# A deformable convolution's table with two rows per entry instead of four corners, read two neighbouring entries at a time

### What does this kernel compute?

```python
def _L1_conv_ref(x, w_off, b_off, w_d, b_d, w1, b1, g1, beta1, w2, b2, g2, beta2):
    def deform_conv3x3(x, offset, w, b):
        ...
        py = y0[None, None] + ky[None, :, None, None] + off[:, :, 0]
        px = x0[None, None] + kx[None, :, None, None] + off[:, :, 1]
        y_lo = jnp.floor(py)
        x_lo = jnp.floor(px)
        ly = (py - y_lo)[:, None]
        lx = (px - x_lo)[:, None]
        ...
        v00 = gather(y_lo, x_lo)
        v01 = gather(y_lo, x_lo + 1)
        v10 = gather(y_lo + 1, x_lo)
        v11 = gather(y_lo + 1, x_lo + 1)
        sampled = v00 * (1 - ly) * (1 - lx) + v01 * (1 - ly) * lx + v10 * ly * (1 - lx) + v11 * ly * lx
        out = jnp.einsum('bckhw,ock->bohw', sampled, w.reshape(w.shape[0], C, K * K))
        return out + b[None, :, None, None]
    offset = conv3x3(x, w_off, b_off)
    d_out = deform_conv3x3(x, offset, w_d, b_d)
    out = jax.nn.relu(batchnorm(conv3x3(x, w1, b1), g1, beta1))
    out = batchnorm(conv3x3(out, w2, b2), g2, beta2)
    return jax.nn.relu(d_out + out)

x = x + _L1_conv_ref(_gn(x), ...)      # _gn: group normalization, 32 groups
```

### Which lines change?

An entry of the table holds two corners instead of four, the pixel at (y, x) and the one below it (1 KB). A gather starts at entry (y, x) and reads 2 KB, so it brings that entry and its right neighbour. Each image is stored twice instead of four times (four stores of 1 MB instead of eight), two entries of zeros are added behind the last image, and one border column fewer is zeroed. The source of the gather is viewed in rows of two entries, and the index counts elements, so VectorE multiplies it by 2 * C in the instruction that adds the image's base. The order of the weights of the corners follows the new order of the gathered data.

```diff
--- before.py
+++ after.py
@@ -1232,6 +1232,7 @@
 
 
 
+    d["columns"] = nc.dram_tensor("columns", (B * TW * TW + 2, 2, C), F32, kind="Internal").ap()
     with ExitStack() as ctx:
         def sb(name, shape, dt=F32):
             return ctx.enter_context(nc.sbuf_tensor(name, shape, dt))
@@ -1240,9 +1241,13 @@
             keep.append(nc.alloc_semaphore(name))
             return keep[-1]
 
+        def columns_of(n):
+            own = d["columns"][ds(n * TW * TW, TW * TW)]
+            return own.rearrange("(y x) k c -> y x k c", x=TW)
+
         g_avg, ident = sb("n_gavg", [C, C]), sb("n_ident", [C, C])
         w1, b1 = sb("n_w1", [C, K, C]), sb("n_b1", [C, 1])
-        zeros = sb("n_zeros", [TW, 4 * C])
+        zeros = sb("n_zeros", [TW, 2 * C])
         x1 = sb("n_x1", [C, 2, HW])
         h1 = sb("n_h1", [C, 2, H + 2, PADW])
         flat = sb("n_flat", [C, HW])
@@ -1448,16 +1453,18 @@
             pool.sem_inc(y1_stored, 2)
             pool.wait_ge(zero_s, 1)
             with pool.Fori(0, B) as n:
-                table = d["table"][ds(n, 1)].rearrange("a y x k c -> (a y) x (k c)")
+                table = columns_of(n).rearrange("y x k c -> y x (k c)")
                 for e in (0, TW - 2, TW - 1):
                     pool.dma_start(table[e], zeros[:]).then_inc(zero_st, 16)
+                for e in (0, TW - 1):
                     pool.dma_start(table[1:TW - 2, e], zeros[0:TW - 3]).then_inc(zero_st, 16)
 
                 y_rows = d["y1"][ds(n, 1)].rearrange("a c r w -> (a c) r w")
                 for r in (0, H + 1):
                     pool.dma_start(y_rows[0:64, r], zeros[0:64, 0:W]).then_inc(zero_st, 16)
                     pool.dma_start(y_rows[64:128, r], zeros[0:64, 0:W]).then_inc(zero_st, 16)
-            pool.wait_ge(zero_st, 16 * 10 * B)
+            pool.dma_start(d["columns"][B * TW * TW:].rearrange("e k c -> e (k c)"), zeros[0:2]).then_inc(zero_st, 16)
+            pool.wait_ge(zero_st, 16 * (9 * B + 1))
             with pool.Fori(0, B // 2) as i:
                 for j in range(2):
                     n = 2 * i + j
@@ -1469,17 +1476,16 @@
                     pool.sem_inc(spare, 1)
                     y_rows = d["y1"][ds(n, 1)].rearrange("a c r w -> (a c) (r w)")
                     pool.dma_start(y_rows[:, W:W + HW], y1[:, j].rearrange("p s n -> p (s n)")).then_inc(y1_st, 16)
-                    table = d["table"][ds(n, 1)].rearrange("a y x k c -> (a y) x k c")
+                    table = columns_of(n)
                     for y in range(2):
-                        for x in range(2):
-                            for r in range(2):
-                                rows = table[r + 1 - y:r + 1 - y + H].rearrange("(t q) x k c -> q x t k c", q=2)
-                                pool.dma_start(rows[0, 1 - x:1 - x + W, :, 2 * y + x], turned[r * W:(r + 1) * W, j]).then_inc(table_st, 16)
+                        for r in range(2):
+                            rows = table[r + 1 - y:r + 1 - y + H].rearrange("(t q) x k c -> q x t k c", q=2)
+                            pool.dma_start(rows[0, 1:1 + W, :, y], turned[r * W:(r + 1) * W, j]).then_inc(table_st, 16)
                     pool.wait_ge(h1_st, 16 * n + 16)
                     pool.sem_inc(h1_stored, 1)
                     pool.wait_ge(y1_st, 16 * n + 16)
                     pool.sem_inc(y1_stored, 1)
-                    pool.wait_ge(table_st, 128 * n + 128)
+                    pool.wait_ge(table_st, 64 * n + 64)
                     pool.sem_inc(turned_free, 1)
 
 
@@ -1722,7 +1728,7 @@
 
         @block.gpsimd
         def _(pool):
-            table = d["table"].rearrange("b y x k c -> (b y x) (k c)")
+            table = d["columns"].rearrange("(n x) k c -> n (x k c)", x=2)
 
             def gather(st, j, k):
                 g = (K * j + k) % GSLOTS
@@ -1731,7 +1737,7 @@
                 for t in range(TILES):
                     q = t * K + k
                     pool.indirect_dma_start(got[:, g, t], None, table,
-                                            bass.IndirectOffsetOnAxis(index[:, j, q:q + 1], 0)).then_inc(got_ld[g], 16)
+                                            bass.IndirectOffsetOnAxis(index[:, j, q:q + 1], 1)).then_inc(got_ld[g], 16)
 
             with pool.Fori(0, NST // 2) as i:
                 for j in range(2):
@@ -1782,12 +1788,12 @@
                 lk.link(nc.vector.tensor_tensor(frac[:], pos[:], whole[:], ALU.subtract))
                 lk.link(nc.vector.scalar_tensor_tensor(flat[:], whole[:, 0], float(TW), whole[:, 1], ALU.mult, ALU.add))
                 lk.wait()
-                lk.link(nc.vector.tensor_scalar(index[:, j], flat[:], base[:, ds(st, 1)], None, ALU.add))
+                lk.link(nc.vector.tensor_scalar(index[:, j], flat[:], base[:, ds(st, 1)], float(2 * C), ALU.add, ALU.mult))
                 lk.link(nc.vector.tensor_scalar(rest[:], frac[:], -1.0, 1.0, ALU.mult, ALU.add))
                 lk.wait()
                 for y, a in enumerate((rest, frac)):
                     for x, b in enumerate((rest, frac)):
-                        ins = nc.vector.tensor_tensor(wts[:, j, 2 * y + x], a[:, 0], b[:, 1], ALU.mult)
+                        ins = nc.vector.tensor_tensor(wts[:, j, 2 * x + y], a[:, 0], b[:, 1], ALU.mult)
                         if x == 1 or y == 1:
                             lk.link(ins)
                 lk.wait()
```

### What did one profiled run look like?

How to read it: one execution, slowest core, us unless ns; L and a number is a source line. 1 busy time by engine, 2 the same in 40 slices (tenths; PEclk the granted TensorE clock), 3 DMA queues, 4 the chain that set the end, 5 groups by cost and what they waited for, 6 DMA issues and landing times. The chain is left out here.

```text
span 8829.9 us, 204167 instructions
## 1 busy us (share of the span) xinstructions
PE 6908.3 (78%) x64497; PEld 4429.7 (50%) x64497; DVE 6562.5 (74%) x14322; ACT 4922.9 (56%) x9503; POOL 5299.2 (60%) x6423
## 2 busy tenths in 40 slices
PE   6799888888888888888888787477777777777770
PEld 2488666666666666666666566222222222222220
DVE  7677688887878888788888754477777777777773
ACT  3222288887778878788887621244444444444441
POOL 1100176776667676676767711377777777777770
PEclk8899899998899999999999898788888888888885
DMA  5322277777777777777877678777777777777778
GB/s 216 131 71 70 82 184 174 175 180 166 176 166 178 171 174 174 171 180 167 184 173 173 178 212 228 197 230 231 227 230 230 230 228 229 230 231 228 229 223 318
DMA packets 659704, 1687.62 MB, mean 191 GB/s; under 512 B 77879, under 2 KB 85815, under 8 KB 648511
## 3 DMA queue, kind: packets, MB, share of 16 engines
q1 hardware_dynamic: 404719, 819.38, 37.3%
q0 software_dynamic: 226384, 806.38, 30.9%
q10 hardware_dynamic: 27648, 50.34, 1.6%
HBM read 1425.35 MB, written 250.46 MB: 190 GB/s over the span
## 5 line engine op out<-in xcount | busy, mean ns | idle before, releaser
L1733 POOL DMA_INDIRECT f_got<-table,f_index x2312 | 2276.7, 985 | 743.8 <-issue 731.0
L1810 DVE SCALAR_TENSOR_TENSOR f_samp<-f_got,f_wts,f_samp 128x128 f32<-128x128 f32 x6912 | 1974.5, 348 | 627.2 <-ACT f_samp L1667 470.1
L932 POOL TENSOR_TENSOR s_prodp<-s_prodp 128x384 f32<-128x384 f32 (+1 forms) x2048 | 1495.2, 730 | 1000.4 <-DVE s_prodp L1178 785.5
L1009 PE MATMUL s_ps_s<-s_fx,s_tent 64*128 64x96 f32 x24576 | 1713.5, 290 | 253.0 <-ACT s_tent L1073 229.7
L1009 PEld LDWEIGHTS s_ps_s<-s_fx,s_tent 64*128 64x128 f32 x24576 | 1555.5, 199 | 686.9 <-ACT s_tent L1073 392.1
L1073 ACT ACTIVATE s_tent<-s_dist 128x512 f32<-128x512 f32 x2304 | 1428.6, 620 | 467.2 <-PE s_ps_s L1014 319.4
L1068 ACT ACTIVATE s_dist<-s_px,s_jcol 128x512 f32<-128x512 f32 x2304 | 1624.3, 705 | 32.4 <-issue 24.7
L1667 ACT ACTIVATE f_samp<-f_got,f_wts 128x128 f32<-128x128 f32 x2312 | 738.4, 390 | 1220.5 <-DMA f_got<-table,f_index 1199.7
L1178 DVE TENSOR_TENSOR s_prod<-s_ps_s,s_roww 128x768 f32<-128x768 f32 x1280 | 1200.3, 949 | 247.4 <-PE s_ps_s L1009 177.6
L1178 DVE TENSOR_TENSOR s_prodp<-s_ps_s,s_roww 128x768 f32<-128x768 f32 x1024 | 972.8, 950 | 451.9 <-PE s_ps_s L1009 247.1
L1191 DVE TENSOR_REDUCE s_samp<-s_prod 128x128 f32<-128x768 f32 x1280 | 1205.2, 942 | 0.0
(11 more groups left out here) (210 smaller groups left out, 7623.4 us busy)
## 6 DMA issues: line engine op xcount, KB each, us to landing
s_px<-px_pos SPq DMA_DIRECT2D x1152, 512.0 KB, 6.4
table<-n_turned POOLq DMA_DIRECT2D x64, 1024.0 KB, 28.0
f_got<-table,f_index POOLq DMA_INDIRECT x2312, 3.8
o_win<-off SPq DMA_DIRECT2D x66, 330.0 KB, 3.0
f_win<-h SPq DMA_DIRECT2D x65, 330.0 KB, 5.5
s_fx<-fx SPq DMA_DIRECT2D x128, 160.0 KB, 7.4
f_y<-y SPq DMA_DIRECT2D x64, 320.0 KB, 4.3
ym_pos<-o_ym POOLq DMA_DIRECT2D x65, 288.0 KB, 2.4
```

The costliest lines, as they stand in the source:

```text
L932: nc.gpsimd.tensor_tensor(row(to, wide), row(to, wide), row(by, wide), ALU.add).then_inc(add_s, 1)
L1009: ins = nc.tensor.matmul(at(slice(0, C)), tent[own, l % 3, t * 128:(t + 1) * 128], fx[own, j, r0:r0 + count, g:g + CPG], start=True, stop= ...
L1733: pool.indirect_dma_start(got[:, g, t], None, table, bass.IndirectOffsetOnAxis(index[:, j, q:q + 1], 0)).then_inc(got_ld[g], 16)
L1810: ins = nc.vector.scalar_tensor_tensor(out, src, w, out, ALU.mult, ALU.add)
```

### How long did it take before?

| | us |
|---|---|
| time, median of 3 | 8830.27 (8821.8 to 8831.27) |
| the profiled execution's own time | 8831.65 |
| its span in the profile | 8829.9 |
| TensorE busy | 6908.3 (78%) |
| VectorE busy | 6562.5 (74%) |
| GpSimd busy | 5299.2 (60%) |
| ScalarE busy | 4922.9 (56%) |
| DMA: moved in all | 1687.62 MB, mean 191 GB/s |

### What did the forecast say?

Stores were taken to bound the table-filling stage and GpSimd's gathers the sampling stage. Periods -78, tail -20 and zero stores -2 us sum to -100 us, none hidden because a barrier separates the stages: 8730 us, range 8700 to 8770.

### What happened to the run time?

Change in run time: -1.1%.

After the change the kernel takes 8734.15 us (median of 4, 8718.14 to 8756.04) against 8830.77 us before it (median of 4, the three times given before and one more): ratio 0.9886, 95% interval 0.9854 to 0.9919. The profiled execution after has a span of 8736.8 us, 93.1 us less than before.

A forecast was written before the change was run, and what follows sets the result against it.

The forecast's parts named there:

- The next stage's gathers would cost the same: Sampling stage: 2,312 GpSimd gathers, 985 ns each, still bring 2,048 contiguous bytes per partition, so same instruction time, no change.
- the rival: Sampling stage: a gather starting inside an entry's pair costs GpSimd 0.1 us more, adding 231 us, about 8960 us; slower 0.08.
- Seven periods would fall to the 51 us of the computation alone, -78 us: Table-filling stage: stores drain in under 45 us, inside the compute, so seven periods fall from 62.1 to about 51 us: -78 us.
- The tail would be 20 us shorter: Last y1 store to next stage's first load, 59.5 us: 4.2 MB less to write, by the same rate a third: -20 us.
- The excess over the computation was put down to waiting for the software queue: Table-filling stage: eighth table store issued after some 40 us; normalization in an even image waits up to 20.7 us behind it.
- Fewer zero stores, -2 us: Zeroing of the table: fewer zero stores after the change, claimed to save 2 us.

### Why was the prediction right, and where its reasons were not?

**The main cause.** The fourth stage stored a table of 8.4 MB per image, four shifted copies, beside the normalized image (h1) and the first convolution's output (y1). GpSimd took the next image's stores only when all ten of an image had landed, and this chain, and not the computation, set the pace: 63.0 us an image by the stores of h1, (5546.85 - 5168.62)/6. The computation of an image needs less than 53 us. With two copies instead of four the stores fit behind the computation: the stage's period (the mean time from one image's y1 store to the next's) fell from 62.1 to 52.8 us (65.5 us over seven images), and the tail (from the last y1 store to the next stage's first load), in which only stores drain, from 59.5 to 32.0 us (27.5 us). That is 93.0 of the 93.1 us between the two profiled spans. When the changed kernel was made to store its four table parts a second time into a tensor that nobody reads, with everything else of the change kept, period and tail were 62.0 and 59.0 us again and the kernel took 8834.47 us, beside 8840.64 us of the kernel before (ratio 0.9997, 0.9981 to 1.0014). With the changed kernel's 4.2 MB written in eight stores and as many pieces as before, the period stayed at 52.7 us, so it is the bytes, and not the number of stores, that the period followed.

**The next stage's gathers would cost the same: right.** 2,312 gathers took 984 ns each after, 985 before, and the rival, 0.1 us more for each and about 8960 us in all, did not come about. A gather that starts at any entry of 1 KB and reads 2 KB costs GpSimd no more than one that starts at an entry of 2 KB; in a kernel with entries of 512 bytes, which samples other pixels, it was 983 ns.

**Seven periods would fall to the 51 us of the computation alone, -78 us: right in kind, too large by 12 us.** The 51 us were read from the second image, image 1, whose last statistics ended 51.6 us after the y1 store before it (5164.30 - 5112.69). Cutting 51.6 to 51 is 4 us of the error over seven periods. The rest is that image 1 is an odd one. After the change the y1 stores lie 51.9, 54.8, 51.2, 54.7, 51.2, 54.7 and 51.2 us apart: an even image opens a turn of the loop, and there VectorE normalizes the image (2.42 us) just ahead of its first matmuls, instead of beside the image before. TensorE waits 7.29 us at the start of an even image and 4.26 us at that of an odd one, 38.9 us in seven waits, before the change as after it, so 3.0 of the 3.6 us between the two kinds of image could have been read there. With two table stores per image instead of four the period was 52.6 us, which shows that stores no longer enter into it.

**The tail would be 20 us shorter: right in kind, too small by 7.5 us.** It was scaled from the share of the bytes, 4.2 of 12.3 MB (the trace has 12.7). But a byte of the table drains more slowly than one of y1 or h1, and h1 left the tail too: before, the last h1 store was issued 0.8 us ahead of the last y1 store (5546.85 and 5547.66), after it 20 us ahead (5465.50 and 5485.46), once the queue had been emptied in time. The view of the transfers from the last y1 store on, before the change (from 5548 to 5606 us), in 40 equal parts of 1.45 us (busy tenths and GB/s):

```profile
DMA  9988999999989999999999999999999730049994
GB/s 517 385 288 379 452 452 362 170 175 175 169 150 234 178 175 237 192 158 172 266 181 181 249 229 169 201 277 195 226 277 209 178 105 25 0 96 178 178 181 90
```

In the first seven parts, h1 and y1, with rows of 16 KB and more, go out at some 290 to 520 GB/s; after them, the table, by its access pattern in pieces of 512 bytes, at 150 to 280 GB/s, with the DMA engines as busy. Near the end they run empty: the eighth table store was issued at 5597.85 us. The view from 5596 to 5600 us, in 40 parts of 0.1 us:

```profile
DMA  1111110101000000000000000000000000098699
GB/s 41 41 41 41 41 41 0 41 0 41 0 0 0 0 0 0 0 0 0 0 0 0 0 0 0 0 0 0 0 0 0 0 0 0 0 205 205 164 246 205
```

Two table stores of 1 MB are worth 11.3 us in the tail (32.0 against 20.7 us with two stores fewer), so four would be 22.6 us. The 4.9 us that are left of the 27.5 are shared between h1, 2.2 MB that no longer lie in the tail, and the eighth store, which went out alone: from the last packet of the other stores (5597.09 us) to the next stage's load took 10.1 us, against 1.9 us from the last packet to that load after the change. That is 8.2 us for one store, where one in the stream costs 5.7; what remains for h1 is some 2.4 us by this estimate (no run moved h1 or the eighth store's wait alone). The two errors, 12 and 7.5 us, went against each other; that the total was met more closely than either term is luck.

**The excess over the computation was put down to waiting for the software queue: not the main cause, and its share is open.** The step read the 40 us wait ahead of the eighth table store, and the late release of the h1 buffer behind it, as what stretched the period. The late release is ruled out: with the buffers of h1 and y1 released ahead of that store, in the kernel before, VectorE's stall was gone and the time was 8831.09 us, 0.9996 of before; the next buffer, that of the transposed image, held ScalarE for 80.4 us instead. The wait for the queue alone does not make the loss either: with the changed kernel's stores split into eight of half the channels the eighth store waited 24.88 us again, yet the period was 52.7 us. But in the kernel before the wait was not free. In all eight images the eighth store was issued only 0.7 to 0.8 us after the last packet of the other stores, and the DMA engines moved nothing for 2.4 us. For image 0 it is 9.8 us from that last packet (5158.83 us) to the next image's h1 store (5168.62 us), where a store in the stream costs 5.7. So some 4 of the 9.3 us by which the period fell may belong to that wait, an estimate; without it the stores would still have needed some 58 us, more than the computation's 52.7. No run had eight full stores without the wait. The step gave the right sign because four stores of 1 MB fewer take away both the bytes and the wait.

**Fewer zero stores, -2 us: not seen.** The first y1 store came 3 us later after the change, less than the stages ahead scatter. Ahead of it GpSimd waited 20.0 us for VectorE before the change and 26.1 us after, so zero stores that end sooner only lengthen that wait.

### What carries over to other kernels?

A stage that writes its data several times to save a later stage address work should be costed by the drain of those writes against the computation beside it, image by image: here the writes were free up to the computation's period and cost their drain beyond it and in the tail ahead of a barrier. When a gather can read neighbouring entries in one contiguous piece, half of the copies can go; here the gather's cost did not change (984 and 985 ns). A long wait to issue ahead of a store, and a buffer that comes free late behind it, say first that much is queued; before such a wait is taken for the cause, ask which buffer would hold the next engine if it were gone, and look whether the DMA engines run empty before the store goes out, as they did here for 2.4 us. Where a loop is unrolled twice, read the period from both halves of a turn.

### What did the runs show of the hardware?

- A software-queued store of 1 MB, by its access pattern 2,048 pieces of 512 bytes, took about 5.7 us of drain at the end of the stage (11.3 us for two), some 185 GB/s, while h1 and y1, in rows of 16 KB and more, went at up to 517 GB/s in a slice of 1.45 us.
- Halving the pieces to 256 bytes at the same volume of 4.2 MB cost 6.6 us more in the tail (38.6 against 32.0 us), and 39.7 against 32.9 us from the y1 store to the last landing: about a fifth longer, not twice, with 2.4 us of it the empty queue ahead of the eighth store. The Trainium skill, "DMA: Bandwidth & Descriptors", section "Specifications", asks for transfers of at least 512 bytes for full rate, as smaller ones are read, modified and written; the runs agree in direction. That pieces of 512 bytes already drain far below the rate of long rows, the rows of the tail show.
- GpSimd could issue seven table stores behind y1 and had to wait with the eighth, with pieces of 512 bytes (39.38 us) and of 256 bytes (24.88 us) alike; right behind an h1 store it at times paused 5 to 6 us ahead of the seventh as well (6.24 us for image 1 of the kernel before). The eighth went out only once all that was queued had landed: in the kernel before, the DMA engines then moved nothing for 2.4 us in each of the eight images. In these kernels the queue's room went by the number of pieces or stores and not by bytes; which of the two was not tried.
